# Second chunk's count made at once and its sort begun earlier; one-hots of five chunks made by ScalarE

### Which function is being tuned?

```python
def _L0_gnn_ref(x, edge_row, edge_col, edge_val, weight_l, bias_l, weight_r, bias_r):
    h = x @ weight_l
    msgs = edge_val[:, None] * h[edge_col]
    agg = jax.ops.segment_sum(msgs, edge_row, num_segments=N)
    out = agg + bias_l
    out = out + x @ weight_r + bias_r
    return out
...
x = x + _L0_gnn_ref(_layernorm(x, axis=-1), src, dst, edge_weight, ...)
x = x + _L0_ffn_ref(_layernorm(x, axis=-1)[None], ...)[0]
```

### Which lines change?

The second chunk's count (`count_all`) and its totals are made ahead of the first add of the first chunk, where they were one fifth at each of the first five blocks. Its bases are added at block 1 in one go (`place_all`) and not in three blocks from the sixth on. Its ranks, its ten halves and its table come four blocks sooner: halves at blocks 6 to 15 instead of 10 to 19, the table at 16 instead of 20. TensorE waits for the second chunk's totals behind the first aggregate. ScalarE makes the weighted one-hots of chunks one to five, not of the first alone, with one instruction for the second step of a block's tiles; VectorE makes those of the last chunk only.

```diff
-FIRST_SLOT = (0, UN) + (0,) * (SC - 2)
-HALF_SLOTS = (None, (10, 11, 12, 13, 14, 15, 16, 17, 18, 19)) + ...
+FIRST_SLOT = (0, 1) + (0,) * (SC - 2)
+HALF_SLOTS = (None, (6, 7, 8, 9, 10, 11, 12, 13, 14, 15)) + ...
-TABLE_SLOT = (None, NB - UN) + (NB - UN - 1,) * (SC - 2)
+TABLE_SLOT = (None, 16) + (NB - UN - 1,) * (SC - 2)
...
-            def first_hot(g, us):
+            def early_hot(s, g, us):
                 for u in us:
-                    at = TAB[0] + g * (UN * POP[0]) + u * POP[0]
-                    for j in range(POP[0]):
+                    at = TAB[s] + g * (UN * POP[s]) + u * POP[s]
+                    for j in range(POP[s]):
                         act.activation(apart[:, j, :], iota_node[:, :], ACT.Abs,
                                        bias=t_src[:, bass.ds(at + j, 1)], scale=-1.0)
                     act.drain()
-                    for j in range(POP[0]):
-                        act.activation(alike[:, j, :], apart[:, j, :], ACT.Relu, bias=1.0, scale=-1.0)
+                    act.activation(alike[:, 0:POP[s], :], apart[:, 0:POP[s], :], ACT.Relu, bias=1.0, scale=-1.0)
                     act.drain()
-                    for j in range(POP[0]):
+                    for j in range(POP[s]):
                         last = act.activation(hot[:, u * NJ + j, :], alike[:, j, :], ACT.Copy,
                                               scale=t_w[:, bass.ds(at + j, 1)])
-                    last.then_inc(S["first_hot_ready"], 1)
+                    last.then_inc(S["early_hot_ready"], 1)
...
                 index_group(s, 0, range(0, 2))
                 if s == 0:
                     act.wait_ge(S["h_stored"], NG * 16)
-                    first_hot(0, range(0, 2))
+                early_hot(s, 0, range(0, 2))
                 keep_carried(s)
                 next_records(s + 1)
                 index_group(s, 0, range(2, UN))
-                if s == 0:
-                    first_hot(0, range(2, UN))
+                early_hot(s, 0, range(2, UN))
                 with act.Fori(1, NG) as g:
-                    if s == 0:
-                        index_and_hot(g)
-                    else:
-                        index_group(s, g)
+                    index_and_hot(s, g)
...
-                if s == 1 and t == UN - 1:
+                if s == 1 and t == 0:
                     pe.wait_ge(S["max_ready"], 1)
                     base(1)
...
+            def count_all(s, of, run_of):
+                wide = WIDE[s]
+                dve.tensor_tensor(in_blk[:, 0:NB * wide].rearrange("p (b c) -> p b c", c=wide),
+                                  blk[:, None, s * CC + (CC - wide):(s + 1) * CC].broadcast_to([EP, NB, wide]),
+                                  of[:, :, None].broadcast_to([EP, NB, wide]), ALU.is_equal)
+                dve.drain()
+                for k in range(NG):
+                    own = slice(k * UN * wide, (k + 1) * UN * wide)
+                    dve.tensor_tensor_scan(count[:, own], run_of, in_blk[:, own], 0.0, ALU.mult, ALU.add)
...
+            def place_all(s):
+                wide = WIDE[s]
+                countT = count[:, 0:NB * wide].rearrange("p (b c) -> p b c", c=wide)
+                dve.wait_ge(S["base_ready"], s + 1)
+                dve.tensor_tensor(countT, countT, b(7)[0:EP, 0:NB, None].broadcast_to([EP, NB, wide]), ALU.add)
...
+                dve.tensor_tensor(count[:, 0:NB * wide], count[:, 0:NB * wide], in_blk[:, 0:NB * wide], ALU.mult)
...
-                if s == 1 and t < UN:
-                    count_group(1, t, blk_const, run_const)
-                    if t == UN - 1:
-                        totals(1)
-                if t == first:
+                if s == 1 and t == first:
+                    place_all(1)
+                if s > 1 and t == first:
                     place_group(s, 0)
                     place_group(s, 1)
...
                 add_block(S, g + s * NG, g, u)
-                if g == NG - 1:
+                if g == NG - 1 and s == SC - 2:
                     hot_block(s + 1, 0, u)
-                elif s > 0:
-                    hot_block(s, g + 1, u)
-
+
+            count_all(1, blk_const, run_const)
+            totals(1)
             for s in range(SC - 1):
                 for t in range(NB):
                     sort_step(s + 1, t)
                     add_and_next(s, t)
```

More of the change, by code:

```diff
@@ L63 @@
 EPS = 1e-5
-FIRST_SLOT = (0, UN) + (0,) * (SC - 2)
-HALF_SLOTS = (None, (10, 11, 12, 13, 14, 15, 16, 17, 18, 19)) + ((5, 6, 7, 9, 10, 11, 13, 14, 16, 17),) * (SC - 2)
+FIRST_SLOT = (0, 1) + (0,) * (SC - 2)
+HALF_SLOTS = (None, (6, 7, 8, 9, 10, 11, 12, 13, 14, 15)) + ((5, 6, 7, 9, 10, 11, 13, 14, 16, 17),) * (SC - 2)
 START_HALVES = (16, 17, 19, 20, 22, 23, 24, 25)
-TABLE_SLOT = (None, NB - UN) + (NB - UN - 1,) * (SC - 2)
+TABLE_SLOT = (None, 16) + (NB - UN - 1,) * (SC - 2)
 FLT_MAX = 3.4028234663852886e38
@@ L177, in graph_moe @@
         eps = sb("eps", [P, 1], f32)
-        apart = sb("apart", [P, POP[0], P], f32)
-        alike = sb("alike", [P, POP[0], P], f32)
+        apart = sb("apart", [P, max(POP[:-1]), P], f32)
+        alike = sb("alike", [P, max(POP[:-1]), P], f32)
         eps_root = sb("eps_root", [P, 1], f32)
@@ L269, in graph_moe @@
             "run_ready rec_ready calm row_ready xr_ready tail_ready rank_ready sort_used sort_done table_ready "
-            "idx_ready hot_ready first_hot_ready agg_done acc_added "
+            "idx_ready hot_ready early_hot_ready agg_done acc_added "
             "x2_ready tp2_ready xt2_ready lg_ready lmax_ready exp_ready hote_ready pos_ready place_ready "
@@ L614, in first_hot, with index_and_hot @@
                     act.drain()
-                    for j in range(POP[0]):
-                        act.activation(alike[:, j, :], apart[:, j, :], ACT.Relu, bias=1.0, scale=-1.0)
+                    act.activation(alike[:, 0:POP[s], :], apart[:, 0:POP[s], :], ACT.Relu, bias=1.0, scale=-1.0)
                     act.drain()
-                    for j in range(POP[0]):
+                    for j in range(POP[s]):
                         last = act.activation(hot[:, u * NJ + j, :], alike[:, j, :], ACT.Copy,
                                               scale=t_w[:, bass.ds(at + j, 1)])
-                    last.then_inc(S["first_hot_ready"], 1)
-            def index_and_hot(g):
+                    last.then_inc(S["early_hot_ready"], 1)
+            def index_and_hot(s, g):
                 for u in range(UN):
-                    index_group(0, g, (u,))
-                    first_hot(g, (u,))
+                    index_group(s, g, (u,))
+                    early_hot(s, g, (u,))
             def keep_carried(s):
@@ L855, in sort_half, with aggregate @@
                 last.then_inc(S["sort_used"], 1)
-            def aggregate(Q, n, u, tiles, fetched_tiles, own=None, first=False):
+            def aggregate(Q, n, u, tiles, fetched_tiles, own=None, early=False):
                 pe.wait_ge(Q["acc_added"], n * UN + used(AG, u))
@@ L867, in aggregate @@
                 pe.wait_ge(Q["fetch"][u], fetched_tiles * 16)
-                if first:
-                    pe.wait_ge(S["first_hot_ready"], n * UN + (u + 1))
+                if early:
+                    pe.wait_ge(S["early_hot_ready"], n * UN + (u + 1))
                 else:
-                    pe.wait_ge(Q["hot_ready"], n * UN + (u + 1) - (NB if Q is S else 0))
+                    pe.wait_ge(Q["hot_ready"], n * UN + (u + 1) - ((SC - 1) * NB if Q is S else 0))
                 for j in range(tiles):
@@ L883, in sum_group @@
                     aggregate(S, g + s * NG, u, tiles, g * POP[s] + (ahead + tiles),
-                              own=g + ((s - 1) * NG + 1) if u == s - 1 else None, first=(s == 0))
+                              own=g + ((s - 1) * NG + 1) if u == s - 1 else None, early=(s < SC - 1))
             for t in range(NB + 1):
@@ L1123, in place_group @@
                 dve.tensor_tensor(count[:, own], count[:, own], in_blk[:, own], ALU.mult)
+            def place_all(s):
[3 more added lines that the diff above has]
+                dve.tensor_tensor(countT, countT, b(7)[0:EP, 0:NB, None].broadcast_to([EP, NB, wide]), ALU.add)
+                dve.drain()
+                dve.tensor_scalar(past[:, 0:wide], countT[:, NB - 1, :], float(SPAN_TAIL[s] * P),
+                                  float(CAP - SPAN_TAIL[s] * P), ALU.is_gt, ALU.mult)
+                dve.drain()
+                dve.tensor_tensor(countT[:, NB - 1, :], countT[:, NB - 1, :], past[:, 0:wide], ALU.add)
+                dve.drain()
+                dve.tensor_tensor(count[:, 0:NB * wide], count[:, 0:NB * wide], in_blk[:, 0:NB * wide], ALU.mult)
             def carry_on(s):
@@ L1292, in sort_step @@
                 first = FIRST_SLOT[s]
-                if s == 1 and t < UN:
-                    count_group(1, t, blk_const, run_const)
-                    if t == UN - 1:
-                        totals(1)
-                if t == first:
```

(8 more changed lines are left out.)

### Where does the old version spend its time?

How to read it: one execution, slowest core, us unless ns; L and a number is a source line. 1 busy time by engine, 2 the same in 40 slices (tenths; PEclk the granted TensorE clock), 3 DMA queues, 4 the chain that set the end, 5 groups by cost and what they waited for, 6 DMA issues and landing times.

```text
span 863.9 us, 14279 instructions
## 1 busy us (share of the span) xinstructions
PE 689.7 (80%) x4538; PEld 560.4 (65%) x4538; DVE 653.7 (76%) x1796; ACT 284.2 (33%) x706; POOL 520.8 (60%) x541
## 2 busy tenths in 40 slices
PE   4895885898769876887678856787783999999995
PEld 3683664576547654766456635676672999999995
DVE  5885999798999998988798855566554676666762
ACT  5569742000100010000000001232241677776661
POOL 6007755777777777777777777777714044444433
PEclk9796798699989998999899987878875999999998
DMA  7122322333333333333333345555523344445510
GB/s 226 63 70 89 104 84 80 104 105 104 106 106 105 105 104 104 106 105 106 102 108 105 104 130 177 166 166 163 166 91 109 125 108 117 113 130 136 142 22 9
DMA packets 52144, 96.41 MB, mean 112 GB/s; under 512 B 10404, under 2 KB 34932, under 8 KB 52084
## 3 DMA queue, kind: packets, MB, share of 16 engines
q0 software_dynamic: 27136, 64.67, 27.3%
q1 hardware_dynamic: 24660, 30.71, 10.8%
q10 hardware_dynamic: 288, 0.26, 0.1%
HBM read 83.06 MB, written 13.76 MB: 112 GB/s over the span
## 4 chain that ended last, share of the span: by engine, by line
PE 50%; DVE 35%; issue 7%; DVEq 3%; DMA 2%; ACT 1%; POOL 1%; ACTq 0%; POOLq 0%
PE bank L873 14%; DVE late L1170 9%; PE bank L1013 7%; PE bank L1014 7%; PE bank L1015 7%; DVE late L305 6%; DVE early L1194 6%; PE ps_sort L853 5%; DVE nodes L1204 3%; PE bank L863 2%; DVE steps L1099 2%; DVE rank L1140 2%; PE bank L865 1%; PE bank L808 1%; DMA landed<-h_rows,idx 1%
## 5 line engine op out<-in xcount | busy, mean ns | idle before, releaser
L466 POOL DMA_INDIRECT landed<-h_rows,idx x440 | 421.7, 959 | 191.3 <-issue 120.4
L873 PE MATMUL bank<-landed,early 128*128 128x256 f32 x880 | 253.2, 435 | 76.3 <-issue 46.9
L873 PEld LDWEIGHTS bank<-landed,early 128*128 128x128 f32 x880 | 178.3, 214 | 126.1 <-issue 70.5
L598 ACT ACTIVATE idx<-t_dst 128x3 uint32 (+4 forms) x150 | 30.2, 203 | 422.6 <-PE bank L873 422.5
L853 PE MATMUL ps_sort<-late 125*128 125x150 bf16 x1650 | 132.0, 231 | 30.7 <-DVE late L1170 29.7
L853 PEld LDWEIGHTS ps_sort<-late 125*128 125x128 bf16 x1650 | 107.8, 98 | 62.6 <-DVE late L1170 55.2
L1170 DVE TENSOR_SCALAR late<-iota_rank,rank 125x512 bf16<-125x512 f16 (+1 forms) x425 | 129.3, 363 | 0.0
L1204 DVE TENSOR_TENSOR nodes<-nodes,bank 128x256 f32<-128x256 f32 x150 | 61.8, 412 | 85.5 <-PE bank L873 84.7
L1194 DVE TENSOR_SCALAR early<-iota_node,t_src,t_w 128x128 f32<-128x128 f32 x400 | 115.7, 358 | 0.0
L490 POOL DMA_INDIRECT landed<-norm_rows,row_from x32 | 33.9, 1059 | 111.0 <-ACT row_from L723 60.9
L1536 DVE TENSOR_TENSOR hid<-early,hid 128x490 fp32r<-128x490 f32 x64 | 42.6, 666 | 48.4 <-ACT early L744 48.3
(11 more groups left out here) (203 smaller groups left out, 1090.6 us busy)
## 6 DMA issues: line engine op xcount, KB each, us to landing
late<-in_L_ffn_w_dram SPq DMA_DIRECT2D x16, 1024.0 KB, 5.3
landed<-h_rows,idx POOLq DMA_INDIRECT x440
h_rows<-early SPq DMA_DIRECT2D x5, 640.0 KB, 3.4
norm_rows<-early SPq DMA_DIRECT2D x5, 640.0 KB, 3.8
nodes<-in_x_dram SPq DMA_DIRECT2D x4, 640.0 KB, 7.3
out_dram<-nodes SPq DMA_DIRECT2D x4, 640.0 KB
nodes<-in_x_dram SPq DMA_DIRECT2D x1, 512.0 KB
out_dram<-nodes SPq DMA_DIRECT2D x1, 512.0 KB
```

Of the source, the lines that this page charges most:

```text
L466: pool.indirect_dma_start(fetched[:, u * NJ + j, :], None, h_rows, bass.IndirectOffsetOnAxis(ap=idx[:, u, j:j + 1], axis=0)).then_inc(Q["f ...
L873: last = pe.matmul(b(AG[u])[:, 0:D], lhsT=hot[:, u * NJ + j, :], rhs=fetched[:, u * NJ + j, :], start=(j == 0 and own is None), stop=(j == ...
```

### How fast was the old version?

| what | before |
|---|---|
| median of 3 runs | 866.35 us (866.28 to 868.58) |
| the profiled execution: its time, its span | 865.63 us, 863.9 us |
| PE, DVE, ACT, POOL busy | 689.7, 653.7, 284.2, 520.8 us |
| POOL: gathers of rows (L466) | 440, 959 ns each |
| DVE: weighted one-hots (L1194) | 400, 115.7 us in all |
| DVE: rank one-hots (L1170) | 425, 129.3 us in all |
| DVE: count and scan of a fifth (L1095, L1099) | 541 and 938 ns |
| DVE: add of the bases, product with the mask (L1115, L1123) | 540 and 550 ns |
| ACT between index copies of a first-chunk block (76.11, 78.21, 80.31 us) | 2.1 us |
| last gather of the graph layer | begins at 630.71 us |

### Did it help?

Change in run time: -0.56%.

The kernel after takes 860.45 us (median of 19 executions), the kernel before 865.48 us in the same comparison: ratio 0.9944, 95% interval 0.9934 to 0.9954, so 0.56% faster. A second comparison on another chip gave 0.9967 (0.9950 to 0.9984). The two intervals meet only at their edges; a gain of about half a per cent fits both.

A forecast was written before the change was run, and what follows sets the result against it. GpSimd's queue of gathers was taken as the bound, with 10.5 us of first-chunk stalls to win. The earlier sort was to leave 2.1 us and shorter gathers perhaps 1 us more: 863.3 us, range 860.0 to 866.4.

The forecast's parts named there:

- the first step of the forecast: From 140 to 660 us GpSimd bounds the kernel: one gather per 1.25 us, 0.3 us between them, no index waits.
- the price of VectorE's one-hots: In chunks after the first, VectorE's one-hots run beside GpSimd's queue; taking them away buys nothing directly.
- shorter gathers: Gathers slightly long while VectorE writes one-hots may give back 1 us more.
- an earlier sort is worth little: First chunk: index copy moves to block 21, seven gathers still to come; of 10.9 us, 2.1 us are left.
- The second sort's halves: First chunk, VectorE: first half of the sort at about 86.1 us instead of 96.95 us, 10.9 us sooner.
- The way to slower: ScalarE holds an index copy behind one-hots, starving GpSimd 1 us at each of four chunk changes: 870 us; slower 0.09.

### Why was the prediction right, and where it was off?

The forecast was 863.3 us, faster, within 860.0 to 866.4 us; 860.45 us were measured, at the low edge. It counted from 866.35 us, the median of three executions; over 19 the kernel before takes 865.48 us, which is 0.9 us of the 2.85 us between forecast and result. In a second comparison the kernel after took 861.1 us beside 864.0 us (0.9967), close to the gain of 3.05 us that was forecast.

- **The main cause: GpSimd's queue of gathers ends about 4.4 us sooner.** From its first gather to its last it takes 559.6 and 559.5 us in two traces after, 564.2 and 563.7 us before. From 140 us to the last gather GpSimd waits 0.3 us between gathers and no more, before and after (once 0.55 us, in a second trace of before), so whatever shortens a gather or removes a stall in the first chunk moves the queue's end. That GpSimd is the bound was the first step of the forecast, and the gaps bear it out. That each microsecond of the queue is one of the kernel's time is not shown: 4.4 us of queue went with 5.0 and 2.9 us of time in two comparisons.
- **The larger part is that VectorE no longer makes the weighted one-hots of chunks two to five.** With the one-hots moved to ScalarE alone the kernel took 861.6 us beside 864.3 us (0.9966, interval 0.9950 to 0.9982), and the queue 560.2 us. With the earlier sort alone it took 863.4 us (0.9995, 0.9976 to 1.0014), and the queue 561.4 us. The two intervals overlap a little, from 0.9976 to 0.9982; the queue gives the same order.
- **Behind the first chunk they act through the length of the gathers.** The mean gather of chunks two to five is 958 ns before and 951 ns after; when VectorE was made to write the same one-hots again, into a tile that nothing reads, it was 956 ns and the queue 2.2 us longer than in the kernel after, with VectorE busy for 660.5 us and still no gap over 0.3 us between gathers. By time this kernel could not be told from the kernel after (861.7 and 861.1 us), so the mechanism rests on the traces, one of them of this kernel.
- **The step that failed is the price of VectorE's one-hots.** The forecast said that they run beside GpSimd's queue, so that taking them away buys nothing directly, and that shorter gathers "may give back 1 us more"; the queue behind the first chunk lost 2.55 us (492.45 and 492.15 us before, 489.68 and 489.82 us after). About 1.7 us of it are durations in chunks two to five; the rest, 0.6 us of it in the last chunk, whose one-hots VectorE makes before and after, is not explained. The order of the two parts was thus the wrong way round: the sort was to bring 2.1 us and the one-hots 1 us.
- **The first chunk came out as worked out, in part by luck.** The forecast held that an earlier sort is worth little, since the index copy that ends the last stall then belongs to an earlier block of the first chunk, with seven gathers still to come. So it was: from the first gather to the second chunk's first the kernel after takes 69.91 us where it was 71.75 us. The second sort's halves began 10.3 us sooner (10.9 us forecast), and the last wait of GpSimd ends 61.16 us after the first gather where it ended 71.75 us after it, 10.6 us sooner. But it now ends at the gather of block 21, at 126.96 us, and seven gathers of the first chunk, 8.75 us, still stand ahead of the second chunk's first at 135.71 us: 1.84 us are left (2.1 us forecast). The luck is that the forecast put all of it down to the sort; alone, the sort takes 1.5 us off.
- **The parts don't add.** Alone, the earlier sort takes 1.5 us off the first chunk and ScalarE's making the one-hots 1.3 us, which no step of the forecast had and whose cause is open (one trace; 0.4 us of it may be chance); together it is 1.85 us. With the one-hots already on ScalarE, the earlier sort is worth 0.6 us of the queue.
- **The way to slower did not occur.** It was that ScalarE holds an index copy behind its one-hots and starves GpSimd, above all where one chunk follows another. ScalarE is busy for 517 us instead of 284 us, but no gather waits more than 0.3 us for an index after the first chunk, at the changes of chunk too.

How a VectorE instruction meets a gather can be seen in the kernel before. VectorE's timeline, and then GpSimd's, 143 to 152 us:

```profile
144.08 0.85 DVE L1194 TENSOR_SCALAR early<-iota_node,t_src,t_w 128x128 f32<-128x128 f32 x3
...
146.63 0.85 DVE L1194 TENSOR_SCALAR early<-iota_node,t_src,t_w 128x128 f32<-128x128 f32 x3
...
149.45 0.85 DVE L1194 TENSOR_SCALAR early<-iota_node,t_src,t_w 128x128 f32<-128x128 f32 x3
```

```profile
143.26 0.95 POOL L466 DMA_INDIRECT landed<-h_rows,idx  x1 [0.30 <-issue]
144.51 0.98 POOL L466 DMA_INDIRECT landed<-h_rows,idx  x1 [0.30 <-issue]
145.80 0.95 POOL L466 DMA_INDIRECT landed<-h_rows,idx  x1 [0.30 <-issue]
147.05 0.99 POOL L466 DMA_INDIRECT landed<-h_rows,idx  x1 [0.30 <-issue]
148.34 0.95 POOL L466 DMA_INDIRECT landed<-h_rows,idx  x1 [0.30 <-issue]
149.59 1.02 POOL L466 DMA_INDIRECT landed<-h_rows,idx  x1 [0.30 <-issue]
```

The gathers at 144.51, 147.05 and 149.59 us begin while three one-hots run, and they take 0.98, 0.99 and 1.02 us; those between them, which begin beside a scan, take 0.95 us. In all of chunks two to five of this trace a weighted one-hot ran at the start of 43% of the gathers over 0.97 us and of 20% of the others. Other work of VectorE lengthens gathers too: in the kernel after the four longest of chunks two to five, 1.17 to 1.30 us, all begin beside its product with the mask.

The Trainium skill's page "SBUF — State Buffer", section "Who interferes with whom", says that a `tensor_scalar` of VectorE can run in a mode that takes the pair of ports that it shares with GpSimd, and that descriptor generation of GpSimd's transfers is then held up. The traces agree in direction, with 958 against 951 ns; no run here shows which port it was. The rank one-hots, also `tensor_scalar`, hold some gathers up for long (the last section), but in the kernel after 62 of the 67 gathers of chunks two to five that begin beside one take no more than 0.97 us; why is not shown.

### What carries over to other kernels?

Look for the engine whose gaps are all the same small size, here 0.30 us in 390 gathers, even when the chain of waits hardly names it: its stalls and the length of its own instructions are then the first places to look. A step that is moved forward gains what the bound engine's stalls still held, not the distance by which it moved: here, together with the other part of the change, 10.3 us sooner were worth 1.85 us, since seven gathers had to be issued in any case. Work off the critical path can still cost, by a few nanoseconds on each instruction of the bound engine; compare that engine's mean duration before and after, and put the work back as a spare to see whether it is the cause.

### What did the runs show of the hardware that was not expected?

Gathers that meet nothing take 0.94 to 0.95 us with 0.30 us ahead of each, in all seven traces. That repeats so well that the queue's length, with 0.1 to 0.5 us between traces of one kernel, tells apart kernels that the clock (857.5 to 862.7 us over 19 executions of the kernel after) does not.

From the last gather of the graph layer to the first fetch of an expert's rows the seven traces show 20.55 to 24.57 us, 20.55 and 24.57 us for the same kernel. This stretch alone makes a single pair of traces differ by more than half the change.

In both traces of the kernel after, three gathers in a row take 1.59, 1.43 to 1.44 and 1.77 us, 36.3 to 40.0 us after the first gather. GpSimd's timeline there, and VectorE's (kernel after):

```profile
102.13 1.59 POOL L466 DMA_INDIRECT landed<-h_rows,idx  x1 [0.30 <-issue]
104.03 1.44 POOL L466 DMA_INDIRECT landed<-h_rows,idx  x1 [0.30 <-issue]
105.77 1.77 POOL L466 DMA_INDIRECT landed<-h_rows,idx  x1 [0.30 <-issue]
```

```profile
102.47 1.12 DVE L1190 TENSOR_SCALAR late<-iota_rank,rank 125x512 bf16<-125x512 f16 x4
...
104.21 1.12 DVE L1190 TENSOR_SCALAR late<-iota_rank,rank 125x512 bf16<-125x512 f16 x4
...
106.28 1.12 DVE L1190 TENSOR_SCALAR late<-iota_rank,rank 125x512 bf16<-125x512 f16 x4
```

Each of the three ends 0.13 to 0.14 us after a group of four rank one-hots that VectorE writes in 1.12 us. The kernel with the spare one-hots is the same up to block 20, and there no gather is held so: from 101.92 to 106.62 us they take 0.94 to 0.95 us, and groups are longer instead, 1.24 us at 102.26 us and 1.38 us at 104.11 us. So where such a group and a gather met in this stretch, one of the two was stretched; what decides which is not shown. With only the one-hots moved to ScalarE three such gathers (1.60, 1.43, 1.77 us) come from 45.6 us after the first gather on, and there too each ends 0.13 us behind a group of 1.12 us. In the kernel after they cost nothing that can be seen: GpSimd waits 1.77 us for an index at 49.8 us anyway, and the first chunk takes 69.91 and 69.69 us with them and 70.14 us without them, in the kernel with the spare one-hots.
